# Causal attention on eight cores: other query blocks for each core, and the scores of a tile moved behind four P V products

## The edit

The own blocks become 30, 15, 10 and 9; the last own blocks are 31, 46, 56 and 63. In attention TensorE takes four P V products of the ready tile, then the new scores, then the other eight. VectorE normalizes groups that end in the first eight units of the last tile ahead of the new masks. ScalarE's wait for the P V products of tile t-3 goes. The first block of x is loaded in f32 by the sync engine into a buffer of its own. In the output stage x + bias is added ahead of the matmul's end, and one add is left behind it; the last three stores have a semaphore of their own, waited for at the program's end.

```diff
 GROUPS = [
-    [[4, 7, 8], [10, 11, 12], [13, 14, 15], [16, 17, 18], [19, 20, 21], [22, 23, 24],
-     [25, 26, 27], [28, 29, 30], [31, 32, 33]],
-    [[3, 34, 35], [36, 37, 38], [39, 40, 41], [42, 43, 44], [45, 46, 47]],
-    [[5, 48, 49], [6, 50, 51], [9, 52, 53], [54, 55, 56]],
-    [[0, 57, 58], [1, 59, 60], [2, 61], [62, 63]],
+    [[0, 5, 6], [1, 7, 8], [2, 9, 10], [11, 12, 13], [14, 15, 16], [17, 18, 19], [20, 21, 22],
+     [23, 24, 25], [26, 27, 28], [29, 30, 31]],
+    [[32, 33, 34], [35, 36, 37], [38, 39, 40], [41, 42, 43], [44, 45, 46]],
+    [[47, 48, 49], [50, 51, 52], [53, 54], [55, 56]],
+    [[3, 57, 58], [4, 59, 60], [61, 62, 63]],
 ]
...
         def _(E):
+            E.dma_start(out=x0f, in_=xb[0:128, :]).then_inc(s_x0, 16)
             E.dma_start(out=ids[:], in_=id_i).then_inc(s_id, 16)
...
                 E.wait_ge(s_ex, m + 1)
-                if n < P.nt:
-                    scores(n)
                 for u, unit in enumerate(P.tiles[m]):
                     h, g = unit["h"], unit["g"]
+                    if u == 4 and n < P.nt:
+                        scores(n)
                     if unit["first"] and g >= 2:
...
             for t in range(P.nt + 1):
+                if t >= 1:
+                    for unit in P.tiles[t - 1][:8]:
+                        if "last" in unit:
+                            o_norm(unit)
                 if t < P.nt:
...
                 if t >= 1:
-                    for unit in P.tiles[t - 1]:
+                    for unit in P.tiles[t - 1][8:]:
                         if "last" in unit:
                             o_norm(unit)
...
+                E.tensor_tensor(y, rf(P.bo_at + cc * 2048, 512), rf(P.xr_at + (n % 4) * 2048, 512),
+                                op=ALU.add).then_inc(s_dres, 1)
+                E.wait_ge(s_dres, n + 1)
                 E.wait_ge(s_dmm, n + 1)
-                E.tensor_tensor(y, bank(n % 6), rf(P.xr_at + (n % 4) * 2048, 512), op=ALU.add
-                                ).then_inc(s_dadd, 1)
-                E.wait_ge(s_dadd, n + 1)
-                E.tensor_tensor(y, y, rf(P.bo_at + cc * 2048, 512), op=ALU.add).then_inc(s_dv, 1)
+                E.tensor_tensor(y, bank(n % 6), y, op=ALU.add).then_inc(s_dadd, 1)
...
                 E.wait_ge(s_qk, t + 1)
-                if t >= 3:
-                    E.wait_ge(s_pv, P.pv_tile[t - 3])
                 E.activation(out=rb(P.pt_at[t % 3], w), in_=psa[t % 2][:, 0:w], func=AF.Exp,
```

More of the change, by code:

```diff
@@ L282, in build_nc @@
         s_id, s_cst, s_wr, s_mset = sem("ident"), sem("const"), sem("wr_load"), sem("memsets")
+        s_x0 = sem("x_load_first")
         s_x = [sem(f"x_load{i}") for i in range(4)]
@@ L313, in build_nc @@
         s_xr = [sem(f"xr_load{i}") for i in range(4)]
-        s_dmm, s_dadd, s_dv = sem("out_mm"), sem("out_plus_x"), sem("out_done")
+        s_dmm, s_dres, s_dadd = sem("out_mm"), sem("x_plus_bias"), sem("out_done")
+        s_fin = sem("last_out_stores")
         s_out = [sem(f"out_store{i}") for i in range(3)]
+        x0f = W2.bitcast(F32)[:, 8192:8192 + D]
         block = e(nc.Block())
@@ L614, in out_store @@
                 ob, cc = n // 4, n % 4
-                E.wait_ge(s_dv, n + 1)
+                E.wait_ge(s_dadd, n + 1)
                 E.dma_start(out=out[ob * 128:(ob + 1) * 128, cc * 512:(cc + 1) * 512],
-                            in_=rf(P.yo_at + (n % 3) * 2048, 512)).then_inc(s_out[n % 3], 16)
+                            in_=rf(P.yo_at + (n % 3) * 2048, 512)
+                            ).then_inc(s_out[n % 3] if n < nd - 3 else s_fin, 16)
             for dm in range(sent, min(2, ndm)):
@@ L628, in prog_sync @@
             for i in range(3):
-                E.wait_ge(s_out[i], 16 * len(range(i, nd, 3)))
+                E.wait_ge(s_out[i], 16 * len(range(i, nd - 3, 3)))
         @block.sync
         def _(E):
+            E.dma_start(out=x0f, in_=xb[0:128, :]).then_inc(s_x0, 16)
             E.dma_start(out=ids[:], in_=id_i).then_inc(s_id, 16)
@@ L637, in _ @@
             by_place(E, prog_sync)
+            E.wait_ge(s_fin, 3 * 16)
         def prog_pool(E, P):
@@ L707, in _ @@
         def _(E):
-            for i in range(4):
+            for i in range(1, 4):
                 E.dma_start(out=xs_of(i), in_=xb[i * 128:(i + 1) * 128, :]).then_inc(s_x[i], 16)
@@ L925, in row_stats @@
                 E.wait_ge(s_x4[i % 4], 16)
+            elif i == 0:
+                E.wait_ge(s_x0, 16)
             else:
-                E.wait_ge(s_x[i % 4], 16 * (i // 4) if i >= 8 else 16)
+                E.wait_ge(s_x[i % 4], 16 * (i // 4 - (i % 4 == 0)) if i >= 8 else 16)
             if i >= 2:
@@ L931, in row_stats @@
                 E.bn_stats(bst[:, b * 24 + k * 6: b * 24 + (k + 1) * 6],
-                           x_of(P, i)[:, k * 512:(k + 1) * 512]).then_inc(s_bn, 1)
+                           (x_of(P, i) if i else x0f)[:, k * 512:(k + 1) * 512]).then_inc(s_bn, 1)
             E.wait_ge(s_bn, 4 * (i + 1))
@@ L939, in row_norm @@
             x = x_of(P, i)
-            E.tensor_scalar(x, x, mv[:, 2 * b:2 * b + 1], rsd[:, b:b + 1],
+            E.tensor_scalar(x, x if i else x0f, mv[:, 2 * b:2 * b + 1], rsd[:, b:b + 1],
                             op0=ALU.subtract, op1=ALU.mult).then_inc(s_nrm, 1)
@@ L1224, in prog_scalar @@
             for n in range(4, P.nb * 4):
-                E.wait_ge(s_dadd, n - 3)
+                E.wait_ge(s_dres, n - 3)
                 xr_load(n)
```

## The program it belongs to

```python
xn = layernorm(x)
q = (xn @ Wq + bq).reshape(b, h, t, dh)
k = (xn @ Wk + bk).reshape(b, t, h, dh).transpose(0, 2, 3, 1)
v = (xn @ Wv + bv).reshape(b, t, h, dh).transpose(0, 2, 1, 3)
weights = softmax(einsum('bhtd,bhds->bhts', q, k) * scale + causal_mask)
out = einsum('bhts,bhsd->bhtd', weights, v).transpose(0, 2, 1, 3).reshape(b, t, h * dh)
attn = out @ Wo + bo
# ffn(xn): top-2 routing over 32 experts of rank 16: g from softmax(xn @ Wr), out = sum g (xn U) V
x = x + attn + ffn(xn)
```

## Baseline

| | us |
|---|---|
| Time, median of 3 runs | 2956.3 (2955.59 to 2957.17) |
| The profiled execution's own time | 2955.8 |
| Its span on the slowest core (core 7) | 2954.2 |
| Spans of cores 0, 1, 2, 3 | 2946.1, 2951.4, 2946.1, 2954.1 |
| Spans of cores 4, 5, 6, 7 | 2952.3, 2949.7, 2945.1, 2954.2 |
| Core 7: TensorE busy | 2916.3 (99%) |
| Core 7: ScalarE busy | 1030.1 (35%) |
| Core 5: V products of 48 blocks (L815, 3072 matmuls) | 665.0 |
| Core 7: one mask product on VectorE (L1090) | 0.222 |

### Profiler output for the unedited kernel

How to read it: one execution, slowest core, us unless ns; L and a number is a source line. 1 busy time by engine, 2 the same in 40 slices (tenths; PEclk the granted TensorE clock), 3 DMA queues, 4 the chain that set the end, 5 groups by cost and what they waited for, 6 DMA issues and landing times.

```text
span 2954.2 us, 51650 instructions; the slowest of 8 cores (2945.1 to 2954.2 us)
## 1 busy us (share of the span) xinstructions
PE 2916.3 (99%) x21888; PEld 1747.1 (59%) x21888; DVE 579.8 (20%) x1137; ACT 1030.1 (35%) x1056; POOL 82.2 (3%) x158
## 2 busy tenths in 40 slices
PE   7999999999999999999999999999999999999998
PEld 4444444444444444444444444469999999999743
DVE  3222222222211222222222222001000000010232
ACT  3222122122121000000000000239999999999400
POOL 1000000000000000000000000000000000000000
PEclk9999999999999999999999999999999999999999
DMA  9996877877765552322232322626343432222653
GB/s 162 216 171 144 183 168 150 181 162 159 181 146 132 136 143 86 94 93 81 84 107 69 82 69 68 174 80 156 119 126 114 130 119 97 111 91 85 127 136 102
DMA packets 307959, 371.80 MB, mean 126 GB/s; under 512 B 192449, under 2 KB 259394, under 8 KB 298626
## 3 DMA queue, kind: packets, MB, share of 16 engines
q1 hardware_dynamic: 280594, 212.01, 25.9%
q0 software_dynamic: 21216, 144.76, 21.9%
q10 hardware_dynamic: 5904, 11.54, 1.5%
HBM read 276.39 MB, written 127.40 MB: 137 GB/s over the span
## 4 chain that ended last, share of the span: by engine, by line
PE 96%; DMA 2%; ACT 1%; DVE 0%; issue 0%; ACTq 0%; POOL 0%; SPq 0%; DVEq 0%; POOLq 0%
PE psa L815 30%; PE psa L753 22%; PE psa L858 12%; PE psf L882 7%; PE pso L882 6%; PE psa L841 5%; PE psa L902 5%; PE pso L753 3%; PE psf L753 3%; PE psa L906 1%; ACT rg L1209 1%; DMA kt_scr<-rg 1%; PE pso L782 1%; PE psf L782 1%; DMA rg<-xb 0%
## 5 line engine op out<-in xcount | busy, mean ns | idle before, releaser
L815 PE MATMUL psa<-w,rg 128*128 128x512 bf16 x4096 | 885.4, 379 | 0.0
L1209 ACT ACTIVATE rg<-psa 128x1536 bf16<-128x1536 f32 x578 | 782.4, 1455 | 5.2 <-PE psa L858 3.7
L815 PEld LDWEIGHTS psa<-w,rg 128*128 128x128 bf16 x4096 | 400.4, 98 | 482.1
L753 PE MATMUL psa<-rg 128*128 128x512 bf16 (+1 forms) x3168 | 681.0, 376 | 1.6 <-ACT rg L1146 1.5
L753 PEld LDWEIGHTS psa<-rg 128*128 128x128 bf16 x3168 | 310.0, 98 | 366.6 <-issue 4.8
L858 PE MATMUL psa<-rg 128*128 128x128 bf16 (+2 forms) x4684 | 475.0, 244 | 2.2 <-ACT w L1199 1.1
L858 PEld LDWEIGHTS psa<-rg 128*128 128x128 bf16 x4684 | 348.0, 98 | 22.0 <-issue 2.6
L1033 DVE TENSOR_TENSOR rg<-psa,rg 128x512 bf16<-128x512 f32 x256 | 177.1, 692 | 738.7 <-PE psa L815 654.3
L1159 ACT ACTIVATE rg<-psa,bks 128x512 bf16<-128x512 f32 (+1 forms) x198 | 128.7, 680 | 526.3 <-DMA kt_scr<-rg 267.1
L882 PE MATMUL psf<-rg 128*128 128x129 bf16 x4000 | 290.9, 220 | 2.3 <-issue 2.1
L882 PEld LDWEIGHTS psf<-rg 128*128 128x128 bf16 x4000 | 251.3, 98 | 7.8 <-issue 2.7
(11 more groups left out here) (98 smaller groups left out, 648.0 us busy)
## 6 DMA issues: line engine op xcount, KB each, us to landing
v_scr<-rg SPq DMA_DIRECT2D x64, 516.0 KB, 3.7
kt_scr<-rg SPq DMA_DIRECT2D x64, 512.0 KB, 22.7
xnt_scr<-rg SPq DMA_DIRECT2D x16, 2048.0 KB, 10.7
rg<-xnt_scr SPq DMA_DIRECT2D x16, 2048.0 KB, 9.6
rg<-v_scr POOLq DMA_DIRECT2D x15, 2064.0 KB, 13.7
rg<-xb POOLq DMA_DIRECT2D x60, 512.0 KB, 17.9
rg<-kt_scr POOLq DMA_DIRECT2D x15, 2048.0 KB, 9.0
rg<-xb ACTq DMA_DIRECT2D x40, 256.0 KB, 3.4
```

Of the source, the lines that this page charges most:

```text
L753: mm = E.matmul(bank(s_ % 8, nblk * 128), w1_at(kt, kc), x[:, lo:lo + nblk, kt, :], start=(kt == 0), stop=(kt == KT - 1))
L815: mm = E.matmul(bank(n % 6), x[:, k, kt, :], w2_at(kt, vc), start=(kt == 0), stop=(kt == KT - 1))
L1209: E.activation(out=rb(P.pt_at[t % 3], w), in_=psa[t % 2][:, 0:w], func=AF.Exp, bias=-C_SHIFT, scale=SCALE).then_inc(s_ex, 1)
```

## Forecast, written ahead of the run

The attention loop on cores 1 and 5 was to decide: 2953 - 27.7 + 27 + 44 (loop) + 16 (masks) - 1.5 (start and end) = 3011 us. Range 2978 to 3030 us; slower 0.84.

## Timing with the edit

Run time went up by 1.0%.

The changed kernel took 2987.3 us (median of four runs, 2986.0 to 2989.1), against 2956.0 us of the kernel before on the same chip. The ratio is 1.0104, 95% interval 1.0091 to 1.0116: about 31 us slower. Forecast were 3011 us, in a range from 2978 to 3030. Some executions of a program on eight cores are disturbed by a lower clock on a die; they are left out of every comparison here, which leaves one run of the kernel with ScalarE's wait put back (the undisturbed dies of its three others had cores 1 and 5 at 3005.8 to 3007.8 us, and this run at 3007.6 and 3008.4) and two of the kernel with two products ahead.

What follows compares the result with a forecast made beforehand.

Steps and rivals of the forecast that it cites:

- the loop over the two score buffers: Attention, cores 1 and 5: only 0.12 us spare; four P V products make it 2.80 us per two tiles, 44 us more.
- the short handover: In the attention loop, from the exponential's end to the next weight load: 0.11 us where tight, against 0.23 us seen.
- ScalarE's dropped wait: Ahead of each exponential in attention: it was for products long finished, so dropping it gives next to nothing.
- The masks: Diagonal products among a tile's first four, 64 tiles: scores now wait about 0.25 us each, 16 us more.
- The new blocks: Cores 1 and 5: one block less of K and V saves 27.7 us; 780 tiles becoming 800 cost 27 us.
- Start and end: The earlier first block and the single add at the end may save 1.5 us.
- the other places: Cores other than 1 and 5: they end earlier, so the balance gives the long place nothing.
- The strongest rival: Attention: exponentials keep the pace, queued work covers 0.23 us, about 2949 us; no own chance (faster 0.09, same 0.07).

## Looking back

### Why the direction was forecast rightly and the size too large

**The main cause.** The change made the kernel 31 us slower (2987.3 us against 2956.0) because TensorE takes four P V products between the end of an exponential and the scores that reuse its PSUM buffer, and the diagonal ones among them wait for their masks. With the scores put first again and all else kept, the kernel took 2948.6 us: the order costs 38.6 us, 38.5 of them in the attention stage. Of these, 17.9 us are masks on which the scores now wait (the stage without masks was shorter by that much), and the other 20.6 us go with the loop over the two score buffers.

**Which loop, and why it had been harmless.** TensorE's work for a tile takes 1.345 us, and ScalarE, where work has queued up, finishes exponentials 1.344 us apart, so both are full. Scores, exponential and the next scores into the same buffer also form a chain that may take as long as two tiles, 2.69 us. The prediction read the chain's parts from the profile and found it shorter than that by only 0.12 us. (The parts that it lists add up to 2.65 us; the 0.05 us from a weight load to its matmul go unnamed.) It took the short handover, 0.11 us, from a stretch where the exponential lasts 1.56 us and used it with one of 1.45 us, without a row that has both. For the chain with ScalarE's wait the sum came out all the same: with the four products (0.23 us) and the wait put back two tiles took 2.80 us, 0.11 above 2.69. Without the wait and the products the chain is 2.74 - 0.23 = 2.51 us, 0.18 below 2.69: four products brought it to 2.74 us, and with two (0.115 us) the steady pace stayed at 2.69 us.

**The step that failed: the prediction had it that ScalarE's dropped wait "gives next to nothing", and so put the loop at 2.80 us and its price at 44 us.** The wait was for products long finished, so nothing was ever waited for. But it is an instruction of its own, handled between the end of the scores and the exponential. Core 5 of the kernel before, then after (line, count, duration in ns, first and last start in us):

```profile
L1206 ACTq EVENT_SEMAPHORE  x780: 17/17/17, 1628.4 to 2679.3; - x195
```

```profile
L1208 ACTq EVENT_SEMAPHORE  x777: 17/17/17, 1632.3 to 2679.4; - x195
```

```profile
L1219 ACTq EVENT_SEMAPHORE  x799: 17/17/17, 1600.6 to 2717.0; - x200
```

Two of them stood before an exponential and one is left, and the exponential starts 0.10 us behind the scores instead of 0.15. That took 0.05 to 0.06 us out of a loop that now sets the pace: 2.74 us, not 2.80, and 20.6 us lost, not 44. With the wait put back alone, two tiles took 2.80 us as forecast, the stage grew by another 20.6 us, and the kernel took 3009.9 us. So 41.2 of the 44 us are there with the wait, and the wait alone explains 20.6 of the 23.4 that were missing. That 3009.9 is so near to the forecast's 3011 is in part luck, as its stage also began 3.3 us later than that of the changed kernel. The Trainium skill, in "Perfetto Trace Analysis", section "Identifying Dependency Chains", says that an instruction which waits for several engines may have EventSemaphore instructions inserted ahead of it. The rows above show two where there are two waits, and one even where a single wait is left. The same wait taken out of the kernel before left the time where it was (2958.0 us beside 2957.9) and made cores 1 and 5 only 2 to 3 us shorter, since there TensorE sets the pace. So the step was nearly right for the kernel that was read and wrong for the one that was forecast.

**The other steps.** The masks were put at 16 us, 0.25 us for each of 64 tiles; 17.9 us and 0.28 us were measured. The new blocks were to give cores 1 and 5 27.7 us and take 27: the stage starts 28.5 us earlier, which leaves 0.8 us for the earlier first block, and 20 tiles more at 1.349 us are 27.0. Start and end were put at 1.5 us: they gave 0.8 and 3.5 us. Most of the 3.5 us lies behind the last store's issue, on core 5 before and then after:

```profile
2943.19 0.33 SPq L616 DMA_DIRECT2D out<-rg  x1
```

```profile
2979.80 0.33 SPq L620 DMA_DIRECT2D out<-rg  x1
```

From there to the core's end it is 6.5 us before (2949.7) and 4.0 us after (2983.8). About 0.8 us more lie between the output stage's first matmul and this store, where one add fell away. With the same end, the kernel with the scores first had 4.7 us there; no run isolates either part. The prediction also had the other places end earlier. Core 0 ended 19 us later than before (2965.2 us against 2946.1), as the new order costs it more than the balance saves; with the scores first it ended at 2918.0. The time didn't depend on it. The sum: 3011 less 23.4 for the loop, 1.9 more for the masks, 2.8 less for start and end, is 2986.7 us, against 2987.3.

**The strongest rival**, that the exponentials set the pace and would hide the 0.23 us at 2949 us, fell with the result. Only with the scores first did the changed kernel come out there. ScalarE has next to nothing to catch up with: where work had queued up it started exponentials 1.33 us apart and finished them 1.344 us apart, against TensorE's 1.345. The Trainium skill, in "ScalarE: Activation LUTs", section "What ACT_TABLE_LOAD costs", gives 186 ns and 0.833 ns an element, with 93 ns of overlap back to back: an estimate of 1.37 us for 1536 elements. The trace has 1.45 us for one and, where work had queued up, 1.344 us from end to end, and the measurement decides.

### What to carry to other kernels

With two buffers between two engines that both look full, add up the chain of one buffer (produce, handover, consume, handover, and whatever stands in the producer's order before it may produce again) and compare it with twice the busier engine's work. As long as the chain is the shorter, work moved into it costs nothing in the steady pace: two P V products here. Once it is the longer, as with four products, every part counts, even a wait that is always satisfied. Look also for what the moved work itself waits for, as the masks here. When a change alters which chain sets the pace, price every small step of the change in the new chain, not in the old one.

### What the runs showed of the hardware

A wait of ScalarE that was satisfied long before took 0.05 to 0.06 us of the way from a matmul's end to an activation's start (0.15 us with two waits, 0.10 us with one), though its own record is 17 ns long. Its price over 800 tiles was 20.6 us where it lay in the limiting loop; where it did not, in the kernel before with its 780 tiles, taking it out shortened the stage by 1.6 us. Exponentials that had queued up started 1.33 us apart but finished 1.344 us apart, so the interval of the starts makes ScalarE look faster than it is. And masks cost 17.9 us in 64 tiles, while the view of waits showed 6.5 us: each matmul is recorded 0.22 us long though the next starts 0.058 us later, and short stops hide in that.
